# Moving the last group's stores and the main-key loads across a stage boundary, and seven score banks in an attention's tail

### What is the reference?

```python
x = x + _layernorm(_L0_ffn_ref(_layernorm(x, axis=-1), ...), axis=-1)
x = x + _layernorm(_L1_attn_ref(_layernorm(x, axis=-1), ...), axis=-1)

# _L1_attn_ref: B, N = 4, 1024 tokens; 16 heads of 16, 4 key heads, 4 groups
    q = x @ Wq + bq
    k = x @ Wk + bk
    v = x @ Wv + bv
    ...
    scores = jnp.einsum('bghnd,bhsd->bghns', q, k)
    attn = jax.nn.softmax(scores / SCALE, axis=-1)
    out = jnp.einsum('bghns,bhsd->bghnd', attn, v)
    ...
    return out @ Wo + bo
```

### What does the change do?

The last group's six stores and the loads of the main keys (now all four heads) leave the residual's SyncE program and stand first in the attention's. The wait on the keys' padding goes, since the padding is done by the end of the residual. In the attention's last 64 scores the banks of the maxima are used too, so that seven banks rotate; a bank of the maxima is waited for by its last reduction.

```diff
--- before.py
+++ after.py
@@ -957,6 +957,16 @@
                 sp.dma_start(dst[side + r * DH:side + (r + 1) * DH, kv, :],
                              self.k_dram[part, kv * DH:(kv + 1) * DH, bass.ds(b * N, N)]).then_inc(sems[kv], 16)
 
+    def store_parts(self, sp, g):
+        width = N // 2
+        cols = slice(g * width, (g + 1) * width)
+        for part, source in ((0, self.part_high), (1, self.part_low)):
+            for m in range(2):
+                sp.dma_start(self.q_dram[part, m * P:(m + 1) * P, cols], source[g % 2][m][:, :])\
+                    .then_inc(self.stored[g % 2], 16)
+            sp.dma_start(self.k_dram[part, :, cols], source[g % 2][2][0:NKV * DH, :])\
+                .then_inc(self.stored[g % 2], 16)
+
     def load_first(self, sp, kv):
         self.load_k(sp, self.k_max, self.kmax_in, 0, kv)
         self.load_q(sp, 0, 0, kv)
@@ -1037,13 +1047,7 @@
 
                 def store(g):
                     sp.wait_ge(low_kept, 3 * g + 3)
-                    cols = slice(g * GP, (g + 1) * GP)
-                    for part, source in ((0, part_high), (1, part_low)):
-                        for m in range(2):
-                            sp.dma_start(qkv.q_dram[part, m * P:(m + 1) * P, cols], source[g % 2][m][:, :])\
-                                .then_inc(stored[g % 2], 16)
-                        sp.dma_start(qkv.k_dram[part, :, cols], source[g % 2][2][0:VD, :])\
-                            .then_inc(stored[g % 2], 16)
+                    qkv.inputs.store_parts(sp, g)
 
                 def store_out(g):
                     sp.wait_ge(x_ready, 2 * g + 2)
@@ -1060,17 +1064,13 @@
                     for p in pairs_of(g):
                         if p + HELD < BY_DMA:
                             load(p + HELD)
-                    if qkv is not None and g >= 3:
+                    if qkv is not None and 3 <= g < NG + 2:
                         store(g - 3)
                     if qkv is not None and g == 3 + N // GP:
                         for j in range(2):
                             sp.wait_ge(stored[j], N // GP // 2 * 96)
                     if qkv is not None and 3 + N // GP <= g < 3 + N // GP + NKV:
                         qkv.inputs.load_first(sp, g - 3 - N // GP)
-                    if qkv is not None and g == NG + 1:
-                        sp.wait_ge(qkv.inputs.pads, len(AttentionInputs.SIDES))
-                        for kv in range(NKV - 1):
-                            qkv.inputs.load_k(sp, qkv.inputs.k_main, qkv.inputs.kmain_in, 0, kv)
                     if out_dram is not None and 1 <= g <= NG:
                         store_out(g - 1)
                 if out_dram is not None:
@@ -1291,6 +1291,7 @@
     LEAD = 2 * BLOCK_MAXES
     MAX_AT = 20
     BATCH_EXPS = 2 * NKV * BLOCK_EXPS
+    TAIL = (BLOCKS * BLOCK_MAXES - LEAD) // EACH * GROUPS
     WEIGHED = KT - 1
     MAX_IN = 16 * len(SIDES) * QT
     ended = Phase.ended_semaphores()
@@ -1315,14 +1316,24 @@
         s = {n: ph.sem(n) for n in ("cleared", "v_in", "max_scored", "maxed", "turned", "max_rounded",
                                     "scored", "expd", "weighted0", "weighted1", "o_kept")}
 
-        def bank_of(n):
-
-            at = n % BATCH_EXPS
-            return 1 if at == BATCH_EXPS - 1 else at % 3
-
-        def bank_free(n):
-
-            return n - 1 if n % BATCH_EXPS in (1, BATCH_EXPS - 1) else n - 2
+        def place_of(n):
+
+            if n < TAIL:
+                return 1 if n % BATCH_EXPS == BATCH_EXPS - 1 else n % BATCH_EXPS % 3
+            return (n - TAIL) % 7
+
+        def bank(n):
+            at = place_of(n)
+            return st_ps[at] if at < 3 else mx_ps[(at - 3) // 2][:, (at - 3) % 2 * 512:(at - 3) % 2 * 512 + 512]
+
+        def wait_bank(pe, n):
+
+            at, past = place_of(n), n - 1
+            while past >= 0 and place_of(past) != at:
+                past -= 1
+            ge(pe, s["expd"], past + 1)
+            if at >= 3 and past < 0:
+                pe.wait_ge(s["maxed"], BLOCKS * BLOCK_MAXES - 1 + (at - 3) // 2)
 
         with ph.block() as block:
             @block.gpsimd
@@ -1387,7 +1398,9 @@
                     if h == 1 and b + 1 < B:
                         sp.wait_ge(s["maxed"], (n + 1) * BLOCK_MAXES)
                         inputs.load_k(sp, k_max, kmax_in, b + 1, kv)
-                inputs.load_k(sp, k_main, kmain_in, 0, NKV - 1)
+                inputs.store_parts(sp, N_GROUPS - 1)
+                for kv in range(NKV):
+                    inputs.load_k(sp, k_main, kmain_in, 0, kv)
                 for kv in range(NKV):
                     inputs.load_q(sp, 0, 1, kv)
                 for j in range(2):
@@ -1465,8 +1478,8 @@
                         pe.wait_ge(max_in[n % 2], MAX_IN * (n // 2 + 1))
                         if h == 0:
                             pe.wait_ge(kmain_in[kv], (b + 1) * 96)
-                    ge(pe, s["expd"], bank_free(at))
-                    nc.tensor.matmul(st_ps[bank_of(at)][:, :], k_main[rows, kv, kt * P:(kt + 1) * P],
+                    wait_bank(pe, at)
+                    nc.tensor.matmul(bank(at)[:, :], k_main[rows, kv, kt * P:(kt + 1) * P],
                                      q_stack[h][rows, kv * GROUPS + g, :], start=True, stop=True)\
                         .then_inc(s["scored"], 1)
 
@@ -1516,7 +1529,7 @@
                         past = step - 3
                         ge(act, s["weighted1"], past - (past + KT - 1) // KT)
                         ge(act, s["weighted0"], past)
-                    nc.scalar.activation(probs[at % 16][:, :], st_ps[bank_of(at)][:, :], ACT.Exp,
+                    nc.scalar.activation(probs[at % 16][:, :], bank(at)[:, :], ACT.Exp,
                                          scale=0.25 / (QK_SCALE * QK_SCALE)).then_inc(s["expd"], 1)
                 keep(0)
                 for step in range(BLOCKS * KT):
```

### What does the profiler show before the change?

How to read it: one execution, slowest core, us unless ns; L and a number is a source line. 1 busy time by engine, 2 the same in 40 slices (tenths; PEclk the granted TensorE clock), 3 DMA queues, 4 the chain that set the end, 5 groups by cost and what they waited for, 6 DMA issues and landing times. The chain is left out here.

```text
span 1901.7 us, 42049 instructions
## 1 busy us (share of the span) xinstructions
PE 1625.7 (85%) x15122; PEld 937.0 (49%) x15122; DVE 1428.0 (75%) x2733; ACT 1095.0 (58%) x2216; POOL 472.0 (25%) x583
## 2 busy tenths in 40 slices
PE   6987579999999992758999999999997857989960
PEld 5765479956666661321222222222222646977750
DVE  6767877744444447959999999999990887756658
ACT  3435545523333333616999999999997454534423
POOL 2000256512222226400000000000000025844446
PEclk9999789999999995877999999999998978999985
DMA  8410045421111114430121121111002403444436
GB/s 326 183 38 7 1 132 170 148 65 58 58 60 59 60 37 157 135 111 15 37 62 51 34 64 41 45 53 49 19 13 92 133 1 93 140 125 129 129 114 216
DMA packets 113107, 164.47 MB, mean 86 GB/s; under 512 B 20294, under 2 KB 89804, under 8 KB 110604
## 3 DMA queue, kind: packets, MB, share of 16 engines
q1 hardware_dynamic: 97388, 117.85, 20.5%
q0 software_dynamic: 15520, 43.93, 6.3%
HBM read 89.07 MB, written 72.37 MB: 85 GB/s over the span
## 5 line engine op out<-in xcount | busy, mean ns | idle before, releaser
L1536 DVE TENSOR_REDUCE sa_row_max<-psum 128x1 f32<-128x1024 f32 x512 | 582.5, 1216 | 14.5 <-PE psum L1418 14.5
L1519 ACT ACTIVATE sa_probs<-psum 128x512 f32<-128x512 f32 x1024 | 549.8, 597 | 36.8 <-PE psum L1469 27.2
L1418 PE MATMUL psum<-v_k_max,v_q_stack 48*128 48x512 f16 x1024 | 300.7, 398 | 27.3 <-DVE sa_row_max L1536 16.2
L1449 PE MATMUL psum<-sa_probs,sa_v_now 128*32 128x256 f32 (+1 forms) x3840 | 320.8, 406 | 0.1
L1469 PE MATMUL psum<-v_q_stack,v_k_main 49*128 49x512 f16 x1024 | 309.5, 384 | 1.7 <-ACT sa_probs L1519 1.2
L2093 PE MATMUL psum<-m0w_all,m0fx_xt_high 128*128 x568 | 193.3, 382 | 0.7 <-DVE m0fx_xt_low L2025 0.7
L1469 PEld LDWEIGHTS psum<-v_q_stack,v_k_main 49*128 49x128 f16 x1024 | 64.6, 94 | 220.6 <-ACT sa_probs L1519 209.2
L1449 PEld LDWEIGHTS psum<-sa_probs,sa_v_now 128*32 128x32 f32 x3840 | 75.7, 108 | 189.7 <-issue 99.9
L2039 DVE TENSOR_TENSOR m0fx_ht_low<-psum,m0fx_ht_high 128x512 f16<-128x512 f32 x71 | 49.1, 692 | 134.4 <-ACT m0fx_ht_high L2007 134.4
L1341 POOL TENSOR_SCALAR sa_max_half<-sa_o_sb 128x128 f16<-128x128 f32 x32 | 9.2, 288 | 559.6 <-ACT sa_o_sb L1510 559.6
L1984 POOL DMA_INDIRECT y_rows<-m0fx_y_sb,m0s_all x71 | 68.1, 959 | 274.0 <-DVE m0fx_y_sb L2046 274.0
(11 more groups left out here) (349 smaller groups left out, 3403.2 us busy)
## 6 DMA issues: line engine op xcount, KB each, us to landing
x_rows<-la_blank SPq DMA_DIRECT2D x18, 1032.0 KB, 7.7
v_q_stack<-q_scratch SPq DMA_DIRECT2D x192, 64.0 KB, 2.4
m0s_all<-x_rows SPq DMA_DIRECT2D x71, 129.0 KB, 2.0
m1fx_x_in<-x_rows SPq DMA_DIRECT2D x71, 129.0 KB, 2.3
m0fs_stage<-in_up SPq DMA_DIRECT2D x16, 512.0 KB
m0g_got<-y_rows SPq DMA_DIRECT2D x32, 256.0 KB, 3.7
o_scratch<-sa_o_sb POOLq DMA_DIRECT2D x32, 256.0 KB, 2.5
wo_o_in<-o_scratch SPq DMA_DIRECT2D x32, 256.0 KB, 3.7
```

Source lines behind the costliest of these rows:

```text
L1418: nc.tensor.matmul(mx_ps[m % 2][:, half * 512:(half + 1) * 512], q_stack[h][side:side + ROWS, head, qt * P:(qt + 1) * P], k_max[side:side ...
L1449: last = nc.tensor.matmul(o_ps[32 * g:32 * g + 32, cols], v_now[:, kt, kv, :], probs[(GROUPS * step + g) % 16][:, cols], start=(kt == 0), ...
L1519: nc.scalar.activation(probs[at % 16][:, :], st_ps[bank_of(at)][:, :], ACT.Exp, scale=0.25 / (QK_SCALE * QK_SCALE)).then_inc(s["expd"], 1)
L1536: nc.vector.tensor_reduce(row_max[n % 2][:, at % QT, column:column + 1], mx_ps[m % 2][:, :], AX.X, ALU.max).then_inc(s["maxed"], 1)
```

### How fast was the old version?

| | before |
|---|---|
| median of 3 runs | 1902.68 us (1900.89 to 1902.86) |
| the profiled execution, its time | 1903.41 us |
| its span | 1901.7 us |
| VectorE busy | 1428.0 us (75%) |
| ScalarE busy | 1095.0 us (58%) |
| TensorE busy (matmul) | 1625.7 us (85%) |
| attention, first reduction of maxima to last copy of output | 837.51 to 1460.97 us of the span |

### What was expected?

The prediction took VectorE to pace the attention once SyncE's issues left the boundary, and ScalarE to bound the tail. It summed 1902.7 - 7.1 (boundary) - 0.6 (tail) = 1895.0 us, range 1893.0 to 1898.0.

### What happened to the run time?

Faster: a run takes 0.67% less time than it did.

| | before | after |
|---|---|---|
| median | 1901.79 us (4 runs, 1898.93 to 1902.86) | 1889.40 us (4 runs, 1887.87 to 1890.39) |
| ratio, 95% interval | | 0.9933 [0.9919, 0.9947] |
| the profiled execution, its time | 1903.41 us | 1887.87 us |
| its span | 1901.7 us | 1886.2 us |
| VectorE idle between value copy and first maximum | 8.72 us | 1.06 us |

The kernel is faster by 12.4 us at the medians.

A forecast was written before the change was run, and what follows sets the result against it.

The forecast's parts named there:

- the stage would end with VectorE's value copy: Residual-to-attention boundary: without 24 SyncE issues the stage ends at 828.80 us, the first maximum starting near 830.4, 7.1 us earlier.
- VectorE paces the attention: Attention: VectorE reduces without a break, 35 reductions in 39.81 us, so the boundary's 7.1 us should reach the end.
- the 54 issues now ahead of the first store of maxima: Attention's start: SyncE's issues at 0.47 us each end about 854.9; maxima in place near 862, hidden by some 2.5 us.
- the tail gives 0.6 us and no more: Attention's last two blocks: more banks remove two ScalarE waits of 0.32 us; exponentials keep about 0.5 us each.
- the sum was 1902.7 - 7.1 - 0.6: Whole kernel: 1902.7 us less 7.1 at the boundary and 0.6 in the tail gives 1895.0 us.

### Why the forecast had the way right and the size wrong

The measured outcome's main cause is SyncE's issue time at the end of the residual. Its 24 last transfers took about half a microsecond each to issue, and the stage, which ends for all engines together, waited for them long after VectorE's last work there, the copy of the values, was done: 8.72 us of idle VectorE before its first reduction of maxima, 1.06 us after. With only the loads moved it was 4.27 us and the kernel took 1897.0 us (ratio 0.9979 [0.9970, 0.9989]); with loads and stores moved, but the tail as before, 1.06 us and 1894.1 us (0.9965 [0.9952, 0.9978]); with 24 unrelated small stores issued at the residual's end instead, 9.27 us and 1900.7 us (0.9993 [0.9983, 1.0003]); with the same 24 in the attention's tail, 1.06 us and 1892.3 us (0.9944 [0.9929, 0.9959]). What is moved doesn't matter, where it is issued does. The Trainium skill (Trainium Kernel Development and Optimization, Key Constraints) says that issuing from several engines concurrently only saves the sequencer's issue time. No run here issues these transfers from several engines; that the issue time itself can be what a stage waits for, the traces show, 11.23 us for 24 issues.

The forecast point by point:

- That the stage would end with VectorE's value copy and the first maximum start 7.1 us earlier: right in mechanism, too small in size, 7.66 us in the two traces. It had taken over the distance of 1.64 us between SyncE's last issue and the first maximum; behind VectorE's copy that distance is 1.06 us. The 1.64 us came back when SyncE was last again, with only the loads moved (829.16 to 830.80).
- That VectorE paces the attention, so that the gain reaches the end: right. The maxima kept their 582.5 us, and their idle time apart from the first grew from 5.8 to 6.1 us.
- That the 54 issues now ahead of the first store of maxima stay hidden: right. SyncE came to that store 25.7 us after the first maximum in the second trace of the changed kernel (855.31 less 829.60), forecast 24.5; the 54 issues took 26.3 us (828.88 to 855.19), 0.49 each, where 0.47 was put. The first score followed the first maximum by 35.7 us, as before (837.51 to 873.2 before, 829.60 to 865.3 after); the forecast had reckoned 34.1.
- That the tail gives 0.6 us and no more because the exponentials keep their own pace: a miss in size. The stretch from the last maximum to the last output copy fell from 34.60 to 33.53 us with seven banks alone, 1.07 us (that kernel took 1900.7 us, 0.9997 [0.9987, 1.0008]). The pace was not wholly ScalarE's: with seven banks 32 exponentials and a copy took 15.85 us from start to start, 0.480 us each, while before a run of 28 without a recorded wait took 13.92 us, or (13.92 - 0.60) / 27 = 0.493 us each.
- That the sum was 1902.7 - 7.1 - 0.6, with the rest of the kernel as it stood, to within some 2 or 3 us: this is the step that failed. The two places together give 7.66 + 1.07 = 8.7 us by the trace of before, and that is not a fixed amount. The old end of the stage hung on SyncE's issues and the new one hangs on VectorE's groups, so that quicker groups ahead of the boundary reach the attention in full only in the changed kernel: in the kernel with seven banks and the old boundary the value copy came 2.72 us earlier than in the trace of before, the first maximum only 1.74 us, and the idle time there was 9.69 us. By that trace the boundary is worth 8.63 us and both places 9.7. The first runs were 12.4 us faster, so 2.7 to 3.7 us of them lie at neither place, and the forecast had put everything else at nothing. In one execution of the changed kernel the last value copy, ahead of anything that the change could help, came 5.5 us earlier than before; in another execution of the same program it came 0.3 us earlier. So stages that the change doesn't touch move by several microseconds from one execution to the next, and the forecast took one trace's position of them for granted. Part of the movement goes with dips of TensorE's clock: with a mean of 0.61 and 0.70 in the stretch one group took 10.94 us, with 1.00 it took 8.17. The Trainium skill (TensorE: Matmul & The Clock Gate, "What's actually happening") has the monitor that sets the clock as "free-running", not starting over with the kernel; the traces agree in that one program had the dip in that group once (0.60 and 0.71) and once not.

What stays open: the whole change measured again, six more runs, had a ratio of 0.9943 [0.9928, 0.9959], 7.8 to 13.7 us less. That holds the 8.7 to 9.7 us that the traces show, but the first runs' interval, 10.1 to 15.4 us, holds neither, and the two parts alone add up to 0.9962, 7.2 us. No trace shows where the other 1 to 4 us would be: the kernel with only stores and loads moved had a span of 1891.4 us and the second trace of the whole change 1890.3, 1.1 us apart, just the tail. Whether the rest is chance of the runs or a small effect of the two parts together is not settled.

### What carries over to other kernels?

Where a stage ends for all engines at once, look at what its last program is still doing: a queue that only issues transfers can hold everybody. Transfers that nothing needs before the boundary can go behind it, if the engine that issues them has slack there; count the issues and their deadline on both sides. Ask too what each end of the stage hangs on: when the work before it runs quicker, only the program that waits for that work gains by it in full. And before forecasting a median from one trace, allow for the stages that nobody touched: here they moved by up to 5 us from one execution to the next, more than the range allowed.

### What did the runs show of the hardware that was not expected?

With seven PSUM banks in the tail instead of three, ScalarE's records of an exponential grew from a median of 597 ns to 816 ns while their starts came closer together, from 0.493 to 0.480 us apart: a longer record was not slower work. The first line is of before, the second of after, for the tail's first stretch between output copies (engine, count: duration ns min/median/max, first and last start):

```profile
L1519 ACT ACTIVATE sa_probs<-psum x32: 592/597/658, 1428.6 to 1444.3; 128x512 f32<-128x512 f32 x32
```

```profile
L1532 ACT ACTIVATE sa_probs<-psum x33: 616/816/933, 1415.9 to 1431.7; 128x512 f32<-128x512 f32 x33
```

What a transfer moved did not show in its issue: 24 stores of 8 KB took SyncE 11.23 us, and 24 loads of main keys, 32 KB each, also 11.23 us, 0.47 each. It isn't the same for every issue, though: eight stores of maxima, only 1 KB each, took 4.89 us, 0.61 each.
